# A graph network layer kernel: edges laid across partitions four to a partition, and the permutation undone in TensorE's views

### What does this kernel compute?

```python
h = relu(layernorm(x))                       # x: 50000 x 128, float32
x = x + L0(h, src, dst, edge_type_5)         # 12500 edges, dst sorted
h = relu(layernorm(x))
x = x + L1(h, src, dst, edge_type_16)

# L0: for each of the first 4 relations r (32 output columns each)
msgs = (h @ Ws[r] + bs[r])[src] * (edge_types == r)
out[:, r] = segment_sum(msgs, dst) / clip(segment_sum(mask_r, dst), 1)
# L1: two of these, each followed by layernorm and leaky ReLU
W = einsum('rb,bio->rio', comp, weight)      # 16 relations out of 8 bases
m = (x @ W[et])[src] / count of edges of the same type and dst
x = segment_sum(m, dst) + x @ root + bias
```

### What does the change do?

Partition p of tile t holds edge 4p+t of the group. A group's rows in DRAM are then 125 runs of four rows (2 KB) instead of 500 of one (512 B), in stores and loads alike. Turned rows come out tile by tile (every fourth edge), while the scans want edge order: matmuls that feed a scan write their PSUM output through a permuted view, and what is turned back after a scan is read by PE with a step of four as the stationary operand. The index arrays are loaded with 500 edges on each of 25 partitions instead of 125 on each of 100, converted there, and turned by 12 transposes instead of 3. The other engines' views in the loops stay contiguous.

```diff
-        raw = sb("raw", [NT, 3, P], I32)
-        rawf = sb("rawf", [NT, 3, P])
-        turn = sb("turn", [NT, 3, P])
-        lastf = sb("lastf", [NT, P])
+        raw = sb("raw", [NG, 3, GE], I32)
+        turn = sb("turn", [NG, 3, GE])
+        lastf = sb("lastf", [NG, GE])
...
+        def tiles(ap):
+            return ap.rearrange("c (t p) -> c t p", p=P)
+        def in_tiles(ap):
+            return ap.rearrange("c (p t) -> c t p", p=P)
...
         def rows_of(t, r0, i):
-            return t[bass.ds(i * GE + r0, GE), :].rearrange("(t p) f -> p t f", p=P)
+            return t[bass.ds(i * GE + r0, GE), :].rearrange("(p t) f -> p t f", p=P)
...
-            sp.dma_start(raw[:, SRC_, :], src.rearrange("(t p) -> t p", p=P)).then_inc(ld_idx, 16)
-            sp.dma_start(raw[:, DST_, :], dst_ext[1:1 + E].rearrange("(t p) -> t p", p=P)).then_inc(ld_idx, 16)
-            sp.dma_start(raw[:, OUT_, :], dst_ext[2:2 + E].rearrange("(t p) -> t p", p=P)).then_inc(ld_idx, 16)
+            for m, t in enumerate((src, dst_ext[1:1 + E], dst_ext[2:2 + E])):
+                sp.dma_start(raw[:, m, :], t.rearrange("(g e) -> g e", e=GE)).then_inc(ld_idx, 16)
...
-            nc.gpsimd.iota(slotno[:, :], [[P, NT]], base=E, channel_multiplier=1, **exact)
-            nc.gpsimd.iota(tidx[:, :, TG:2 * TG], [[TG * P, NG], [P, TG]], base=0, channel_multiplier=1)
+            nc.gpsimd.iota(slotno[:, :], [[GE, NG], [1, TG]], base=E, channel_multiplier=TG, **exact)
+            nc.gpsimd.iota(tidx[:, :, TG:2 * TG], [[GE, NG], [1, TG]], base=0, channel_multiplier=TG)
...
             for m in range(3):
-                t = nc.tensor.transpose(E1[0:P, m * 128:m * 128 + NT], turn[:, m, :],
-                                        ident[0:NT, 0:NT])
+                for j in range(TG):
+                    c = (m * TG + j) * 32
+                    t = nc.tensor.transpose(E1[0:P, c:c + NG], turn[:, m, j:GE:TG], ident[0:NG, 0:NG])
...
-            def turn_back(b, cols):
+            def turn_back(b, cols, by_edge=False):
                 for j in range(TG):
-                    t = nc.tensor.transpose(b[0:P, j * D:(j + 1) * D], cols[:, j * P:(j + 1) * P], ident[:, :])
+                    c = cols[:, j:GE:TG] if by_edge else cols[:, j * P:(j + 1) * P]
+                    t = nc.tensor.transpose(b[0:P, j * D:(j + 1) * D], c, ident[:, :])
...
                             t = nc.tensor.matmul(E1[0:P, t_ * 32:t_ * 32 + 2 + BLK + R1],
-                                                 prodc[:, t_ * P:(t_ + 1) * P], take[:, :], start=True, stop=True)
+                                                 prodc[:, t_:GE:TG], take[:, :], start=True, stop=True)
...
-                    nc.tensor.matmul(E2[:, 0:GE], w0t[:, :], fe[:, 0, :], start=True, stop=True).then_inc(s_m0, 1)
+                    nc.tensor.matmul(in_tiles(E2[:, 0:GE]), w0t[:, :], tiles(fe[:, 0, :]), start=True, stop=True
+                                     ).then_inc(s_m0, 1)
...
-                    turn_back(E2, agg[:, 0, :]).then_inc(agg_T, 1)
+                    turn_back(E2, agg[:, 0, :], by_edge=True).then_inc(agg_T, 1)
...
-                        nc.tensor.matmul(E1[:, 0:GE], wt[:, l, 1 + b, :], scaled[:, b % NS, :],
+                        nc.tensor.matmul(in_tiles(E1[:, 0:GE]), wt[:, l, 1 + b, :], tiles(scaled[:, b % NS, :]),
                                          start=(b == 0), stop=(b == B1 - 1)).then_inc(m_mm, 1)
...
-                    nc.tensor.matmul(E2[:, 0:GE], wt[:, l, 0, :], own[:, q, :], start=True, stop=True
+                    nc.tensor.matmul(in_tiles(E2[:, 0:GE]), wt[:, l, 0, :], tiles(own[:, q, :]), start=True, stop=True
                                      ).then_inc(m_own, 1)
...
-                    turn_back(E2, total).then_inc(m_y, 1)
+                    turn_back(E2, total, by_edge=True).then_inc(m_y, 1)
...
-            own_step(v.tensor_copy(rawf[:, :, :], raw[:, :, :]))
-            v.tensor_copy(turn[:, 0:2, :], rawf[:, 0:2, :])
-            own_step(v.tensor_tensor(lastf[:, :], rawf[:, DST_, :], rawf[:, OUT_, :], ALU.is_equal))
+            own_step(v.tensor_copy(turn[:, :, :], raw[:, :, :]))
+            own_step(v.tensor_tensor(lastf[:, :], turn[:, 1, :], turn[:, 2, :], ALU.is_equal))
```

More of the change, by code:

```diff
@@ L47 @@
 NX = 4
-SRC_, DST_, OUT_ = 0, 1, 2
 def gnn_kernel(nc, x, src, dst_ext, dst_both, et_both, et5, w0, b0, v1, comp1, root1, bias1, g1, be1,
@@ L193, in gnn_kernel @@
         looked = [sem("looked0"), sem("looked1")]
-        slots_ready, dests_ready = sem("slots_ready"), sem("dests_ready")
+        slots_ready, rows_ready = sem("slots_ready"), sem("rows_ready")
         d_x = [sem(f"d_x{r}") for r in range(NX)]
@@ L277, in grp, with in_edges, edges_of @@
             return ap[:, bass.ds(i * n, n)]
+        def tiles(ap):
+            return ap.rearrange("c (t p) -> c t p", p=P)
+        def in_tiles(ap):
+            return ap.rearrange("c (p t) -> c t p", p=P)
+        def in_edges(ap):
+            return ap.rearrange("c (t p) -> c p t", p=P)
+        def edges_of(ap):
+            return ap.rearrange("c (p t) -> c p t", p=P)
         def rows_of(t, r0, i):
-            return t[bass.ds(i * GE + r0, GE), :].rearrange("(t p) f -> p t f", p=P)
+            return t[bass.ds(i * GE + r0, GE), :].rearrange("(p t) f -> p t f", p=P)
         def dense_rows(t, n):
@@ L566, in next_rows @@
                     pool.wait_ge(row_stored, 64 * (i - 1))
-                pool.wait_ge(dests_ready, 1)
+                pool.wait_ge(rows_ready, 1)
                 nc.gpsimd.tensor_copy(nowrow[:, q, :], column(tidx, i)).then_inc(row_now, 1)
@@ L1100, in _ @@
             dve.wait_ge(ld_idx, 48)
-            own_step(v.tensor_copy(rawf[:, :, :], raw[:, :, :]))
-            v.tensor_copy(turn[:, 0:2, :], rawf[:, 0:2, :])
-            own_step(v.tensor_tensor(lastf[:, :], rawf[:, DST_, :], rawf[:, OUT_, :], ALU.is_equal))
-            v.scalar_tensor_tensor(turn[:, 2, :], lastf[:, :], float(1 << 20), rawf[:, DST_, :], ALU.mult, ALU.add
+            own_step(v.tensor_copy(turn[:, :, :], raw[:, :, :]))
+            own_step(v.tensor_tensor(lastf[:, :], turn[:, 1, :], turn[:, 2, :], ALU.is_equal))
+            v.scalar_tensor_tensor(turn[:, 2, :], lastf[:, :], float(1 << 20), turn[:, 1, :], ALU.mult, ALU.add
                                    ).then_inc(idx_split, 1)
             dve.wait_ge(idx_turned, 1)
[L1108 to L1111, removed]
+            turned = E1[0:P, 0:3 * TG * 32].rearrange("p (m t g) -> p m g t", m=3, t=TG)[:, :, 0:NG, :]
+            v.tensor_copy(gidx[:, :, 0:TG], turned[:, 0, :, :])
+            v.tensor_copy(gidx[:, :, TG:2 * TG], turned[:, 1, :, :]).then_inc(idx_ready, 1)
+            v.tensor_copy(tidx[:, :, 0:TG], turned[:, 2, :, :]).then_inc(rows_ready, 1)
+            dve.wait_ge(pool_const, 1)
             for r in range(1, 4):
```

### Where does the old version spend its time?

How to read it: one execution, slowest core, us unless ns; L and a number is a source line. 1 busy time by engine, 2 the same in 40 slices (tenths; PEclk the granted TensorE clock), 3 DMA queues, 4 the chain that set the end, 5 groups by cost and what they waited for, 6 DMA issues and landing times.

```text
span 1735.7 us, 27295 instructions
## 1 busy us (share of the span) xinstructions
PE 1363.9 (79%) x6282; PEld 850.4 (49%) x6282; DVE 1254.0 (72%) x3418; ACT 947.9 (55%) x3701; POOL 925.4 (53%) x892
## 2 busy tenths in 40 slices
PE   1776776577777777777679999999996888888885
PEld 1665664455556655666535545455452333333332
DVE  5888787788777778777648788787873666656664
ACT  1666664688888888888725555555550111111211
POOL 7554545776666677766143232232303566666664
PEclk9888888688888888888779999999996999989998
DMA  4344444355554445554323233333322122122221
GB/s 107 83 99 103 97 93 100 97 151 152 150 156 140 136 146 154 155 153 155 117 59 96 85 99 87 91 96 88 101 61 65 51 68 67 53 66 66 55 66 40
DMA packets 182961, 173.72 MB, mean 100 GB/s; under 512 B 45477, under 2 KB 150416, under 8 KB 182914
## 3 DMA queue, kind: packets, MB, share of 16 engines
q1 hardware_dynamic: 124034, 116.40, 23.6%
q0 software_dynamic: 46400, 32.22, 8.6%
q10 hardware_dynamic: 12480, 24.58, 3.9%
HBM read 96.00 MB, written 77.05 MB: 100 GB/s over the span
## 4 chain that ended last, share of the span: by engine, by line
PE 43%; DVE 17%; issue 12%; ACT 10%; DMA 7%; SPq 4%; POOL 4%; DVEq 1%; POOLq 0%; ACTq 0%
PE bank L1019 18%; PE bank L878 7%; PE bank L894 5%; PE bank L1022 5%; PE bank L883 4%; DMA et5b<-in_et 3%; DMA gat<-tab,nowidx 3%; ACT sq_d L715 3%; ACT nd L724 2%; POOL out L681 2%; DVE st_d L1127 2%; POOL gat L650 2%; ACT ne L724 2%; ACT fd L736 2%; PE bank L888 1%
## 5 line engine op out<-in xcount | busy, mean ns | idle before, releaser
L1019 PE MATMUL bank<-scaled,wt 128*128 128x500 f32 x800 | 431.7, 633 | 17.2 <-DVE scaled L1353 17.2
L878 PE MATMUL bank<-ident,nd 125*128 125x125 f32 x1200 | 229.6, 328 | 181.7 <-DVE nd L1148 161.8
L532 POOL DMA_INDIRECT gat<-in_x,nowidx x200 | 253.2, 1266 | 131.3 <-DVE x1e L1315 78.7
L1353 DVE TENSOR_TENSOR scaled<-fe,bank 128x500 f32<-128x500 f32 x400 | 259.4, 670 | 77.4 <-PE bank L1022 62.6
L650 POOL DMA_INDIRECT gat<-tab,nowidx x200 | 243.2, 1216 | 91.8 <-issue 47.0
L715 ACT ACTIVATE sq_d<-bank 125x128 bf16<-125x128 f32 x800 | 208.7, 275 | 147.7 <-PE bank L894 138.5
L878 PEld LDWEIGHTS bank<-ident,nd 125*128 125x128 f32 x1200 | 159.6, 167 | 231.6 <-DVE nd L1148 117.5
L724 ACT ACTIVATE nd<-xin,mv_d 125x128 f32<-125x128 f32 x400 | 164.0, 482 | 107.0 <-DVE mv_d L1143 107.0
L1153 DVE SCALAR_TENSOR_TENSOR zd<-fd 128x500 f32<-128x500 f32 x200 | 134.9, 675 | 72.2 <-ACT fd L736 72.1
L681 POOL DMA_INDIRECT out<-x1b,nowout x100 | 122.4, 1224 | 118.4 <-issue 112.1
L736 ACT ACTIVATE fd<-bank,ln 128x500 f32<-128x500 f32 x200 | 151.7, 759 | 57.9 <-PE bank L878 56.5
(11 more groups left out here) (153 smaller groups left out, 2432.4 us busy)
## 6 DMA issues: line engine op xcount, KB each, us to landing
out<-outr SPq DMA_DIRECT2D x100, 250.0 KB
xin<-in_x ACTq DMA_DIRECT2D x96, 250.0 KB
tab<-ne SPq DMA_DIRECT2D x50, 250.0 KB
tab<-ye SPq DMA_DIRECT2D x50, 250.0 KB
own_dram<-fo SPq DMA_DIRECT2D x50, 250.0 KB, 2.1
own<-own_dram SPq DMA_DIRECT2D x50, 250.0 KB, 5.5
dstb<-in_dst_ext SPq DMA_DIRECT2D x25, 250.5 KB, 4.7
et5b<-in_et SPq DMA_DIRECT2D x25, 250.0 KB, 8.7
```

Of the source, the lines that this page charges most:

```text
L532: pool.indirect_dma_start(out=gat[:, q, j, :], out_offset=None, in_=x, in_offset=bass.IndirectOffsetOnAxis(ap=nowidx[:, q, j:j + 1], axis= ...
L878: t = nc.tensor.transpose(b[:, j * P:(j + 1) * P], rows[:, j, :], ident[0:P, 0:P])
L1019: nc.tensor.matmul(E1[:, 0:GE], wt[:, l, 1 + b, :], scaled[:, b % NS, :], start=(b == 0), stop=(b == B1 - 1)).then_inc(m_mm, 1)
L1353: v.tensor_tensor(scaled[:, b % NS, :], fe[:, q, :], coef_bank[b % NQ][:, 0:GE], ALU.mult).then_inc(m_sc, 1)
```

### How fast was the old version?

| | |
|---|---|
| time, median of 3 | 1745.8 us |
| profiled execution, its own time | 1737.53 us |
| its span | 1735.7 us |
| PE busy | 1363.9 us (79%), 6282 matmuls |
| DVE busy | 1254.0 us (72%) |
| ACT busy | 947.9 us (55%) |
| POOL busy | 925.4 us (53%) |
| mean granted clock of TensorE | 0.885 |
| DMA packets | 182961, of which under 2 KB 150416 |
| queue q1 (SP's transfers) | 124034 packets, 116.40 MB, 23.6% of 16 engines' span |

### What did the forecast say?

PE was taken to bound the message stretch (349.23 of 350 us), with ACT fullest from 370 to 800 us. About 6 us at outr and 3 at handovers, less 1 to 2 at the start, gave about -8: 1,738 us, range 1,715 to 1,765.

### What happened to the run time?

The kernel now needs 2.6% more time.

The kernel after takes 1786.94 us (median of 4 runs, 1784.26 to 1789.59) against 1741.47 us before (4 runs beside it): a ratio of 1.0263, 95% interval [1.0229, 1.0297]. It is slower. The profiled execution has a span of 1782.5 us and a mean granted clock of 0.878.

The account below looks back on a forecast made before the run.

Parts of the forecast that it names:

- I expect both at their old durations: Message matmuls (431.7 us) writing PSUM at a step of four, and turn-back weight loads (244 ns each): no change in duration.
- strongest rival: Spread PSUM writes slow PE by half on 431.7 us: 216 us more, about 1,955 us; slower by over 1%: 0.21 overall.
- I take back about 6 us: At the outr addition, idle 8.5 us behind the stores of out: fewer descriptors were to recover about 6 us.
- gain of 3 us at the handovers: Last stores between stretches, ye's (4.13 us) losing 1 to 1.5 us and one before the first message stretch: together about 3 us.
- The start was priced at 1 to 2 us of loss: At the start, conversions on 25 partitions instead of 100 and 12 turns instead of 3: 1 to 2 us lost.

### Why was the prediction wrong?

The forecast was 1,738 us with a range to 1,765; the kernel went from 1741.5 to 1786.9 us, 2.6% slower. The main cause is that PE's weight loads of the counts, of the first aggregate and of the totals now read SBUF at a step of four float32 (16 bytes). Put alone into the kernel before, this took it from 1738.2 to 1766.8 us (a ratio of 1.0139 for the runs side by side); taken out of the kernel after, it left 1762.9 us, 1.2% above the kernel before instead of 2.6%. The second cause is the joining of rows to 2 KB pieces, which alone gave 1758.1 us, 1.2%. The order of the indices alone came to 1753.6 us beside 1736.8, 1.0%. Alone the three cost 28.6, 19.8 and 16.8 us, together 65 us where the whole change cost 45.5: they overlap, and the parts can't be added.

The kernel works in four passes: counts of edges (to about 295 us), gathers of x with the first layer (to about 869), messages of the first relational layer (to about 1307) and messages of the second.

- **The step that failed first: "I expect both at their old durations", said of stepped PSUM writes and stepped weight loads alike.** For the weight loads it was wrong: they went from 186 to 320 ns in the turns back and from 223 to 323 ns for the counts, and the matmuls behind them from 280 to 298 up to 393 to 417 ns. Over 500 of them PE got 53 us busier (1363.9 to 1417.1). With neighbouring columns put back alone, PE's busy time was 1370.1 us. The row that the prediction read for these loads (244 ns, of `zd`) belongs to turns of the dense rows, whose columns stay neighbours; the loads that the change touches took 186 to 223 ns, and the 200 loads of the counts were not named at all. With the stepped loads alone the counting pass grew by 15 us, the gather pass by 7, the first message pass by 9 and the last, where PE waits for gathers, by 1.5. In the counting pass the granted clock fell with them from 0.87 to 0.78 of full speed, and untouched matmuls got longer as well, which the prediction had no term for. Of the loads themselves, the same line of code took 325 ns with stepped and 188 ns with neighbouring columns. The Trainium skill's page "Advanced Engine Details and Errata", section "SBUF Cachelines", says that a read which touches another 16-byte line at every access pays a penalty. The trace agrees with that rule for these weight loads, and the prediction left it aside.
- **The prediction's strongest rival, stepped PSUM writes that slow the message matmuls, did not occur.** They took 629 ns after and 633 before, and with the stepped PSUM writes alone the kernel took 1738.4 us beside 1738.2. The same page, in "PSUM Cachelines", says that any non-contiguous pattern significantly slows matmuls; for float32 matmuls of 500 columns at a step of four, the measurement says otherwise and decides.
- **"I take back about 6 us" of the wait for the stores of `out`, by fewer descriptors.** SP's issuing did shrink (its waits for work in the gather pass rose from about 90 to about 415 us), and the wait of 8.5 us was gone, but no gain followed from it. With 512 B pieces kept and only the PSUM writes stepped the wait was gone too, and the time was the same, 1738.4 beside 1738.2 us; with stepped loads alone it was 16.0 us. So the wait comes and goes among kernels with the same pieces, and its end can't be put down to the descriptors. What the joined pieces did was to delay loads: those of x, which ACT issues, now land 1.5 to 1.7 us later (9.4 to 9.5 us from issue to last packet, 7.8 before), while DVE is ready for each some 12 us after its issue, on average. DVE's wait for them rose from 1.1 to 18.8 us, and the joined pieces alone made the gather pass 14.2 us longer. With each load issued ahead of four squares, the pass took 573.3 us with joined pieces and 573.2 without: the wait for x was the whole loss there. Why the loads land later, whether because SP, now unhindered, sends its stores in bursts or because 2 KB pieces of one queue hold up those of another, was not told apart.
- **The gain of 3 us at the handovers did not come.** The store of ye that the second round of table gathers waits for landed in 3.96 us instead of 4.13 (3.92 with joined pieces alone, 4.14 with the PSUM step alone): a gain of 0.2 us where 1 to 1.5 was forecast. At the handover before the first message pass of the kernel before the chain of waits ran over ACT, PE and DVE, so there was no store on it to shorten.
- **The start was priced at 1 to 2 us of loss, and the order of the indices itself at nothing.** The index tile of the first gather was written 3.5 us later (at 17.1 instead of 13.6 us), with the whole change and with the index order alone. With the index arrays alone changed, the counting pass with the start was even so 3.6 us shorter, in one profile, and the last pass 13.9 us longer; there gathers land in 4.2 us instead of 3.9, and PE is 9.6 us busier with the same matmuls at a clock of 0.90 instead of 0.92. The prediction never asked in what order rows are gathered. How the 13.9 us come about stays open.

### What carries over to other kernels?

A permuted view is not free on PE merely because PE takes it: here a step in the PSUM write cost nothing and a step in the stationary operand cost the most. Look first for the mean of a weight load that reads as the new one will, and make sure that the row belongs to a load that the change touches. Before crediting a faster queue, list who else waits for transfers, and with how much slack: here stores that nobody gained by got cheaper, and loads with some 3.5 us of slack on average (wanted after 11.9 us, last packet after 7.8, and 0.6 from there to DVE's start) got later. A wait that a profile shows once may be gone in the next kernel without any gain. A load moved ahead in an engine's order brings the wait that frees its buffer with it, and here that cost more in another pass than it saved.

### What did the runs show of the hardware?

- A float32 weight load of 125 columns took 188 ns with neighbouring columns and 325 ns at a step of 16 bytes; the matmul behind it took 273 and 392 ns (medians of one trace).
- With stepped weight loads alone, the granted clock of TensorE in the counting pass fell from 0.87 to 0.78 of full speed, while PE was busy 71% of the pass instead of 64%.
- A float32 matmul of 500 columns that writes PSUM at a step of 16 bytes took what the contiguous one does (629 and 633 ns), accumulation over eight included.
- Joining row pieces from 512 B to 2 KB, with the same bytes, took the queue of SP's transfers from 124034 to 67544 packets. Their share of 16 engines' span hardly changed (22.8 to 24.4% in five kernels with 512 B pieces, 21.7 to 22.8% in four with 2 KB), and another queue's loads took 9.4 to 9.5 us from issue to last packet instead of 7.8 to 8.0.
- Indirect gathers of 512 B rows from a table landed in a median of 3.9 us when most of one transfer's rows lie side by side, and in 4.2 us when they lie four apart (4.0 us in a second kernel with that order).
